# Graph attention and mixture of experts on eight cores: stack halves by transfers within SBUF, one copy moved to ScalarE, and two steps reordered

## The chip, the cores and the metric

The kernel runs on all eight cores of one Trainium2 chip. Each core computes one batch of 1024 rows of 128 features; the cores do not talk to each other, and all run the same program. The time is that of the slowest core, in microseconds. A core has TensorE (PE in the profile), VectorE (DVE), ScalarE (ACT), GpSimd (POOL) and SyncE (SP); here every transfer is issued by SP.

## The reference

```python
x = x + gnn(layernorm(x), adj, ...)
x = x + ffn(layernorm(x), ...)
# gnn, 4 heads of 32 features:
q = heads(x @ Wq.T + bq);  k = heads(x @ Wk.T + bk);  v = heads(x @ Wv.T + bv)
scores = clip(q k / sqrt(32), -10, 10)          # 1024 x 1024 per head
scores = where(adj == 0, -10, scores)
attn = softmax over each chunk of 128 keys;  ctx = sum over the 8 chunks of attn @ v
out = layernorm(ctx @ Wo.T + bo + x) * gamma + beta
# ffn: 8 experts, top 2 by the gate, hidden 256, relu; weighted sum of the experts
```

## The kernel before, in words

Keys lie on partitions. The attention loop has 16 chunks, `g` = 0 to 15: two halves of 512 queries (`qc`), and in each eight chunks of 128 keys (`k`). For each chunk PE computes the scores of heads 0 and 1 (pair 0) and of heads 2 and 3 (pair 1), DVE clips them from above at 0.5 and from below at a bound (`clip`, L931), ScalarE takes the exponential (`exp`, L744), PE sums the probabilities (`sums`, L519) and multiplies with v (`context`, L529), ScalarE forms the reciprocal of the sums (L751, L757), DVE multiplies (`normalise`, L946), and GpSimd adds the chunk to the context (`add_context`, L357). "Scores (0,1)" means chunk 0, pair 1, and so for clip and exp.

The bound holds 0.5 where there is no edge and -0.5 where there is one; it is made from the adjacency in place, two chunks at a time (`make_bound`, "bound i" for chunks 2i and 2i+1): by DVE (L916) for i = 0, 1, 2, 3 and 7 (`BOUND_AT`), by GpSimd (L376) for 4, 5 and 6.

To reach the precision that is wanted, q and k are each split into an upper part, rounded to fp32r by ScalarE (`upper_part`, L727: q_hi, k_hi), and a lower part, the rest, by DVE (`lower_part`, L896: q_lo, k_lo). For each head the four groups of 32 partitions of a stack hold the upper and lower parts of that head's 32 rows, in such an order that one matmul of 128 rows gives the sum of all four products. `stack_q` and `stack_k` hold this for the four heads.

The parts come out of the projections (`project`, L474) with partition p = 32 * head + row. The stacks' first 512 columns are made on PE: `turn_heads` (L489) multiplies the parts with four 0-and-1 matrices per stack, which move each head's 32 rows to all groups, into PSUM; the results are copied to SBUF by ScalarE (L732) and by DVE (L903). The matrices (`turns`, in the trace part of w_lo) are built by GpSimd from `ident` (L398). The second 512 columns go by transfers: `stack_end` (L266 to L275) writes each part to DRAM (`qk_parts`), waits, and reads it back twice into groups of the stack, two loads of 256 KB per part, with the head index now a column index. K's second half is wanted from scores (4,0) on, q's from scores (8,0).

Each engine works down an order written out by hand, with semaphores between the engines. Around the change:
- PE (L573 to L593): projections of q and k, first half; turn_heads(0,0), (1,0), (0,1); scores (0,0); turn_heads(1,1); project(1,1), k's second half, into `pctx[0]`; scores (0,1); scores (1,0); scores (1,1); v's projection in two halves of eight matmuls (L479), the second after k_lo; scores (2,0), ...
- DVE (L1067 to L1090): bound 0, stack copies (0,1), (1,1), out_bias, (0,3), clip (0,0), copy (1,3), clip (0,1), k_lo of the second half, bound 1, clip (1,0), clip (1,1), bound 2, ...
- ScalarE (L781 to L833): stack copies (0,0), (1,0), (0,2), (1,2), exp (0,0), k_hi of the second half, exp (0,1), exp (1,0), ...
- GpSimd: `turns`, the scaling of the query weights in `consts` (L402), then two additions to xn and xall (L411, L413), gate_bias (L424), and the upper and lower parts of the first expert weights, w_hi (L362) and w_lo (L364), four times, then bound 4.
- SP: the loads of x, consts, the first four pieces of the adjacency and w1; k's stack_end; adj 4; q's stack_end; adj 5; adj 6 and 7; w2.

In copy_stack(which, h), 0 stands for q and 1 for k.

Of the kernel before, what the change touches and what calls it, by code (L numbers as in the profile page):

```python
# [79 lines left out]
def build(nc, t):  # L80
    ctx = ExitStack()
    with ctx:
# [130 lines left out]
        s_kept = [[sem(f"s_{n}_{part}_in_dram") for part in ("hi", "lo")] for n in "qk"]  # L213
# [41 lines left out]
        def _(sp):  # L255
# [9 lines left out]
            def stack_end(which, count, done):  # L265

                for lower, ready in enumerate((s_hi, s_lo)):
                    sp.wait_ge(ready, count)
                    sp.dma_start(t["parts"][which, lower], parts[which][lower][:, QC:].bitcast(F32))\
                        .then_inc(s_kept[which][lower], 16)  # L270
                for lower in range(2):
                    sp.wait_ge(s_kept[which][lower], 16)
                    for g in ((lower, lower + 2) if which else (2 * lower, 2 * lower + 1)):
                        sp.dma_start(stack[which][DH * g:DH * (g + 1), :, QC:].bitcast(F32),
                                     t["parts"][which, lower].rearrange("(h r) c -> r h c", h=H)).then_inc(done, 16)  # L275
# [49 lines left out]
        def _(pool):  # L325
# [70 lines left out]
            ident_h = ident[:, :].rearrange("p (h r) -> p h r", h=H)  # L396
# [67 lines left out]
        def _(pe):  # L464
# [29 lines left out]
            def scores(g, pair):  # L494

                qc, k = chunk_of(g)
                if g == 0:

                    pe.wait_ge(s_stA, 2 * pair + 2)
                    pe.wait_ge(s_stD, 2 * pair + 2)  # L500
                else:
                    pe.wait_ge(s_c, 2 * (g - 1) + pair + 1)
# [88 lines left out]
            turn_heads(1, 1)  # L591
            project(1, 1, pctx[0])
            scores(0, 1)  # L593
# [119 lines left out]
        def _(act):  # L713
# [76 lines left out]
            copy_stack(0, 2)  # L790
            def relu(n):
                e = n % E
                act.wait_ge(s_up, n + 1)
                if n >= 2:
                    act.wait_ge(s_m, HC * (n - 1))
                for k in range(HC):
                    act.activation(relu_of(n, k), sc[n % 2][:, k, :], ACT.Relu,  # L797
                                   bias=b1[:, e * HC + k:e * HC + k + 1]).then_inc(s_relu, 1)
# [71 lines left out]
        def _(dve):  # L870
# [205 lines left out]
            copy_stack(0, 3)  # L1076
            for i in range(G):
# [10 lines left out]
                if i == 0:  # L1088
                    lower_part(1, 1, pctx[0], 3)
                if i >= LAG_NORM:  # L1090
                    normalise(i - LAG_NORM)
                if i in BOUND_AT:
                    make_bound(BOUND_AT[i])
                if i == 11:
# [95 lines left out]
```

## Time and profile before

| | us |
|---|---|
| median of 3 runs (136.85 to 136.90) | 136.88 |
| the profiled execution | 136.97 |
| its span, slowest core (core 5); cores 134.3 to 135.2 | 135.2 |
| PE busy | 125.2 (93%) |
| DVE busy | 108.5 (80%) |
| ScalarE busy | 102.0 (75%) |
| GpSimd busy | 92.0 (68%) |

The granted clock of PE is 0.995 to 1.000 of full speed on all cores. The profiled execution takes 1.8 us more than its span. Busy shares are averages over the whole span; the change touches the stretch from 13 to 42 us, where the first scores are made and the attention loop starts. In a timeline a row gives the start, the duration, the instruction with the tile it writes and the tiles it reads, a count, and in brackets the idle time of the engine ahead of it with the instruction that ended it. On DVE an instruction starts up to 0.1 us before the shown end of the one ahead.

### The profile page before, as it was taken

The numbers are of one execution on the slowest core, as the hardware profiler recorded it, in microseconds if no ns is written. First come the engines' busy times: TensorE is split into PE (matmuls) and PEld (weight loads), VectorE is DVE, ScalarE is ACT, GpSimd is POOL, SyncE is SP. The second block draws the span as 40 slices with busy tenths as digits, with TensorE's granted clock in tenths as the row PEclk, the third lists the DMA queues.
The fourth block names the chain that finished last, engine by engine and source line by source line (L and its number), as shares of the span: only waits on it lengthen the run. The fifth ranks groups of instructions, "written<-read, shape, count | busy, mean of one in ns | idle before, by whom it ended". The sixth has DMA issues, their size and how long they took to land.

```text
span 135.2 us, 2134 instructions; the slowest of 8 cores (134.3 to 135.2 us)
## 1 busy us (share of the span) xinstructions
PE 125.2 (93%) x669; PEld 74.0 (55%) x669; DVE 108.5 (80%) x213; ACT 102.0 (75%) x168; POOL 92.0 (68%) x81
## 2 busy tenths in 40 slices
PE   5979968999999999998989999999999999999990
PEld 5946546323333333522334646686788667888860
DVE  1488979999999999999984757599956375989980
ACT  3137665899999997898987299389897399688821
POOL 7220699949449999929946969979969345533570
PEclk9999999999999999999999999999999999999999
DMA  4989836987969950000000001792000006910002
GB/s 113 236 175 339 316 126 184 186 261 178 235 150 250 179 178 1 0 0 0 7 0 0 0 2 14 126 257 78 2 0 0 0 16 170 308 58 0 0 2 78
DMA packets 6555, 14.29 MB, mean 106 GB/s; under 512 B 752, under 2 KB 1408, under 8 KB 6416
## 3 DMA queue, kind: packets, MB, share of 16 engines
q1 hardware_dynamic: 6544, 14.16, 39.5%
q8 instruction: 5, 0.08, 0.2%
q14 instruction: 6, 0.05, 0.2%
HBM read 12.55 MB, written 1.61 MB: 105 GB/s over the span
## 4 chain that ended last, share of the span: by engine, by line
PE 48%; DVE 18%; issue 15%; POOL 12%; ACT 5%; ACTq 0%; POOLq 0%; DVEq 0%
PE scores L637 12%; DVE clipped L931 6%; POOL ctxs L357 6%; PE pden L678 6%; PE misc L571 5%; PE pden L681 3%; PE pctx L678 3%; PE scores L509 2%; PE pden L519 2%; PE pctx L529 2%; DVE st L958 2%; DVE weighted L1121 2%; ACT relu L797 1%; PE scores L489 1%; POOL pick L385 1%
## 5 line engine op out<-in xcount | busy, mean ns | idle before, releaser
L453 POOL TENSOR_TENSOR hid_lo<-weighted,hid_hi 128x512 fp32r<-128x512 f32 x23 | 29.8, 1320 | 13.5 <-ACT hid_hi L805 13.5
L931 DVE SCALAR_TENSOR_TENSOR clipped<-scores,adj 128x1024 f32<-128x1024 f32 x32 | 37.8, 1215 | 1.4 <-PE scores L509 1.2
L744 ACT ACTIVATE probs<-clipped 128x1024 f32<-128x1024 f32 x32 | 33.6, 1054 | 5.7 <-DVE clipped L931 4.9
L357 POOL TENSOR_TENSOR ctxs<-ctxs,part_ctx 128x512 f32<-128x512 f32 x14 | 18.3, 1310 | 10.6 <-DVE part_ctx L946 7.4
L509 PE MATMUL scores<-stack_q,stack_k 128*128 128x512 f32 x64 | 20.3, 427 | 2.7 <-DVE clipped L931 2.3
L509 PEld LDWEIGHTS scores<-stack_q,stack_k 128*128 128x128 f32 x64 | 10.4, 188 | 17.2 <-DVE clipped L931 11.5
L805 ACT ACTIVATE hid_hi<-weighted 128x512 fp32r<-128x512 f32 x32 | 18.5, 638 | 0.0
L529 PE MATMUL pctx<-probs,v 128*32 128x512 f32 x128 | 16.7, 594 | 0.5 <-DVE part_ctx L946 0.5
L519 PE MATMUL pden<-probs,ones 128*32 128x512 f32 x128 | 17.0, 604 | 0.0
L797 ACT ACTIVATE scores<-scores,consts 128x512 f32<-128x512 f32 x22 | 13.7, 666 | 2.9 <-PE scores L637 2.9
L1121 DVE TENSOR_TENSOR weighted<-scores,spread 128x512 f32<-128x512 f32 x22 | 14.0, 679 | 1.8 <-DMA spread<-comb_rows_dram 1.6
L637 PE MATMUL scores<-x_hi,w_hi 128*128 128x512 f32 x32 | 13.3, 415 | 0.3 <-DVE weighted L1121 0.3
L637 PE MATMUL scores<-x_lo,w_hi 128*128 128x512 f32 x32 | 12.6, 393 | 0.0
L637 PE MATMUL scores<-x_hi,w_lo 128*128 128x512 f32 x32 | 12.5, 391 | 0.0
L376 POOL TENSOR_SCALAR adj<-adj 128x1024 f32<-128x1024 int32 x3 | 10.9, 3636 | 1.8 <-DMA adj<-in_adj 1.8
L364 POOL TENSOR_TENSOR w_lo<-w_raw,w_hi 128x512 fp32r<-128x512 f32 x8 | 10.9, 1366 | 0.7
L1129 DVE TENSOR_TENSOR hid_lo<-weighted,hid_hi 128x512 fp32r<-128x512 f32 x9 | 10.3, 1158 | 0.7 <-ACT hid_hi L805 0.7
L757 ACT ACTIVATE rden<-lnden 128x512 f32<-128x512 f32 x16 | 10.0, 623 | 0.1
L571 PE MATMUL misc<-ident 128*128 128x128 f32 x42 | 8.1, 372 | 1.6 <-POOL ident L391 1.6
L529 PEld LDWEIGHTS pctx<-probs,v 128*32 128x32 f32 x128 | 3.9, 110 | 10.5 <-issue 7.8
L946 DVE TENSOR_TENSOR part_ctx<-pctx,rden 128x512 f32<-128x512 f32 x14 | 9.5, 680 | 0.0
L571 PEld LDWEIGHTS misc<-ident 128*128 128x128 f32 x42 | 7.6, 278 | 3.3 <-issue 1.7
(165 smaller groups left out, 210.3 us busy)
## 6 DMA issues: line engine op xcount, KB each, us to landing
adj<-in_adj SPq DMA_DIRECT2D x8, 512.0 KB, 7.3
spread<-comb_rows_dram SPq DMA_DIRECT2D x12, 256.0 KB, 6.0
w_raw<-in_w SPq DMA_DIRECT2D x1, 1024.0 KB, 13.6
stack_k<-qk_parts SPq DMA_DIRECT2D x4, 256.0 KB, 4.3
stack_q<-qk_parts SPq DMA_DIRECT2D x4, 256.0 KB, 5.0
w_raw<-in_w SPq DMA_DIRECT2D x4, 256.0 KB, 8.8
xall<-in_x SPq DMA_DIRECT2D x2, 256.0 KB, 3.9
out_dram<-lnden SPq DMA_DIRECT2D x4, 128.0 KB, 3.9
```

The lines of the kernel that those rows point to most:

```text
L357: pool.tensor_tensor(ctxs[qc][:, :], ctxs[qc][:, :], part_ctx[g % 2][:, :], ALU.add).then_inc(s_add, 1)
L453: pool.tensor_tensor(hid[n % HIDS][1][:, k, :], act_m[n % HIDS][:, k, :], hid[n % HIDS][0][:, k, :].bitcast(F32), ALU.subtract).then_inc(( ...
L509: q = pe.matmul(sc[pair][:, i, :], stack[1][:, h, P * k:P * (k + 1)], stack[0][:, h, QC * qc:QC * (qc + 1)], start=True, stop=True)
L519: q = pe.matmul(pden[DH * h:DH * (h + 1), :], ones[:, :], probs[g % 3][:, h, :], start=True, stop=True)
L529: q = pe.matmul(pctx[g % 2][DH * h:DH * (h + 1), :], v[:, k, DH * h:DH * (h + 1)], probs[g % 3][:, h, :], start=True, stop=True)
L571: pe.matmul(misc[:, 0:P], ident[:, :], ident[:, :], start=True, stop=True)
L637: q = pe.matmul(sc[n % 2][:, k, :], w[:, e, cols], x[:, :], start=(at == 0), stop=(at == 2))
L744: act.activation(probs[g % 3][:, heads, :], clipped[g % 2][:, heads, :], ACT.Exp, scale=-CLIP / HALF)\
L797: act.activation(relu_of(n, k), sc[n % 2][:, k, :], ACT.Relu, bias=b1[:, e * HC + k:e * HC + k + 1]).then_inc(s_relu, 1)
L805: act.activation(hid[n % HIDS][0][:, k, :], act_m[n % HIDS][:, k, :], ACT.Copy).then_inc(s_hh, 1)
L931: dve.scalar_tensor_tensor(out=clipped[g % 2][:, heads, :], in0=sc[pair][:, :, :], scalar=HALF, in1=bound[:, qc, k, :].unsqueeze(1).to_bro ...
L1121: dve.tensor_tensor(act_m[n % HIDS][:, k, :], relu_of(n, k), weight, ALU.mult)\
```

## The change

- SP: for each part the write to DRAM and the wait for it are gone. The two loads per part read the part's second 512 columns in SBUF and write the stack's groups.
- For that the rows of q's and k's weights and biases are reordered on the host, so that a part has partition p = 4 * row + head; the matrices that turn the first half are built from `ident` with the same order.
- ScalarE copies stack q, head 3, behind head 2; DVE no longer does.
- PE does scores (0,1) ahead of project(1,1). The semaphore counts that the first scores wait for are adapted.
- DVE makes bound 1 ahead of k_lo of the second half.

```diff
                 for lower, ready in enumerate((s_hi, s_lo)):
                     sp.wait_ge(ready, count)
-                    sp.dma_start(t["parts"][which, lower], parts[which][lower][:, QC:].bitcast(F32))\
-                        .then_inc(s_kept[which][lower], 16)
-                for lower in range(2):
-                    sp.wait_ge(s_kept[which][lower], 16)
                     for g in ((lower, lower + 2) if which else (2 * lower, 2 * lower + 1)):
                         sp.dma_start(stack[which][DH * g:DH * (g + 1), :, QC:].bitcast(F32),
-                                     t["parts"][which, lower].rearrange("(h r) c -> r h c", h=H)).then_inc(done, 16)
+                                     parts[which][lower][:, QC:].bitcast(F32)).then_inc(done, 16)
...
-            ident_h = ident[:, :].rearrange("p (h r) -> p h r", h=H)
+            ident_h = ident[:, :].rearrange("p (r h) -> p h r", h=H)
...
-                    pe.wait_ge(s_stA, 2 * pair + 2)
-                    pe.wait_ge(s_stD, 2 * pair + 2)
+                    pe.wait_ge(s_stA, (2, 5)[pair])
+                    pe.wait_ge(s_stD, (2, 3)[pair])
...
             turn_heads(1, 1)
+            scores(0, 1)
             project(1, 1, pctx[0])
-            scores(0, 1)
...
             copy_stack(0, 2)
+            copy_stack(0, 3)
...
             output_bias()
-            copy_stack(0, 3)
             for i in range(G):
                 clip(i, 0)
...
-                if i == 0:
-                    lower_part(1, 1, pctx[0], 3)
                 if i >= LAG_NORM:
                     normalise(i - LAG_NORM)
                 if i in BOUND_AT:
                     make_bound(BOUND_AT[i])
+                if i == 0:
+                    lower_part(1, 1, pctx[0], 3)
...
+    by_row = lambda w: np.asarray(w).reshape(H, DH, -1).swapaxes(0, 1).reshape(D, -1)
...
-            [cols(L0_gnn_bq)] + [np.asarray(w).T for w in (L0_gnn_Wq, L0_gnn_Wk, L0_gnn_Wv, L0_gnn_Wo)]
-            + [cols(L0_gnn_bk), cols(L0_gnn_bv), cols(L0_ffn_b1), np.asarray(L0_ffn_Wg)], axis=1)),
+            [by_row(L0_gnn_bq)] + [np.asarray(w).T for w in (by_row(L0_gnn_Wq), by_row(L0_gnn_Wk), L0_gnn_Wv, L0_gnn_Wo)]
+            + [by_row(L0_gnn_bk), cols(L0_gnn_bv), cols(L0_ffn_b1), np.asarray(L0_ffn_Wg)], axis=1)),
```

## Rows read from the trace of the kernel before

**Rows 1.** The chain of waits, 11 to 34 us: start, length, what.
```profile
14.57 0.68 DVE stack_q L903
```

**Rows 2.** The timeline of DVE on core 5, 14 to 29 us.
```profile
15.31 1.22 DVE L931 SCALAR_TENSOR_TENSOR clipped<-scores,adj 128x1024 f32<-128x1024 f32 x1
16.45 0.68 DVE L903 TENSOR_SCALAR stack_k<-pden 128x512 fp32r<-128x512 f32 x1
18.01 1.23 DVE L931 SCALAR_TENSOR_TENSOR clipped<-scores,adj 128x1024 f32<-128x1024 f32 x1 [0.88 <-PE scores L509]
19.15 0.74 DVE L896 SCALAR_TENSOR_TENSOR k_lo<-pctx,consts,k_hi 128x512 fp32r<-128x512 f32 x1
19.81 0.93 DVE L916 TENSOR_SCALAR adj<-adj 128x1024 f32<-128x1024 int32 x1
20.66 2.33 DVE L931 SCALAR_TENSOR_TENSOR clipped<-scores,adj 128x1024 f32<-128x1024 f32 x2
22.92 1.44 DVE L916 TENSOR_SCALAR adj<-adj 128x1024 f32<-128x1024 int32 x1
...
27.67 1.22 DVE L931 SCALAR_TENSOR_TENSOR clipped<-scores,adj 128x1024 f32<-128x1024 f32 x1 [0.32 <-PE scores L509]
```

**Rows 3.** The timeline of DVE on core 2, the same stretch.
```profile
17.82 1.23 DVE L931 SCALAR_TENSOR_TENSOR clipped<-scores,adj 128x1024 f32<-128x1024 f32 x1 [0.88 <-PE scores L509]
...
19.62 0.68 DVE L916 TENSOR_SCALAR adj<-adj 128x1024 f32<-128x1024 int32 x1
...
27.25 1.23 DVE L931 SCALAR_TENSOR_TENSOR clipped<-scores,adj 128x1024 f32<-128x1024 f32 x1 [0.32 <-PE scores L509]
```

**Rows 4.** The timeline of PE on core 5, 14 to 32 us.
```profile
14.49 0.70 PE L509 MATMUL scores<-stack_q,stack_k 128*128 128x512 f32 x2
...
15.97 1.02 PE L474 MATMUL pctx<-xT,consts 128*128 128x512 f32 x2
17.27 1.15 PE L509 MATMUL scores<-stack_q,stack_k 128*128 128x512 f32 x4 [0.28 <-DVE stack_k L903]
...
19.86 1.95 PE L479 MATMUL pctx<-consts,xT 128*128 128x128 f32 x16
...
29.42 0.72 PE L509 MATMUL scores<-stack_q,stack_k 128*128 128x512 f32 x2
30.74 0.73 PE L509 MATMUL scores<-stack_q,stack_k 128*128 128x512 f32 x2 [0.60 <-DVE clipped L931]
```

**Rows 5.** The timeline of ScalarE on core 5, 15 to 19 us.
```profile
15.94 0.60 ACT L732 ACTIVATE stack_k<-misc 128x512 fp32r<-128x512 f32 x1 [1.00 <-PE misc L489]
...
17.53 0.67 ACT L727 ACTIVATE k_hi<-pctx,consts 128x512 fp32r<-128x512 f32 x1
```

**Rows 6.** The timeline of GpSimd on core 5, 6 to 34 us.
```profile
6.73 0.42 POOL L402 TENSOR_SCALAR consts<-consts 128x129 f32<-128x129 f32 x1 [2.62 <-DMA consts<-in_consts]
...
17.06 2.39 POOL L413 TENSOR_TENSOR xall<-xall,rows 128x1024 f32<-128x1024 f32 x1
19.39 0.21 POOL L424 TENSOR_TENSOR gate_bias<-rows 128x8 f32<-128x8 f32 x1
19.56 0.63 POOL L362 TENSOR_SCALAR w_hi<-w_raw 128x512 fp32r<-128x512 f32 x1
...
22.54 1.28 POOL L364 TENSOR_TENSOR w_lo<-w_raw,w_hi 128x512 fp32r<-128x512 f32 x1
...
30.32 3.64 POOL L376 TENSOR_SCALAR adj<-adj 128x1024 f32<-128x1024 int32 x1 [1.82 <-DMA adj<-in_adj]
```

**Rows 7.** SP's queue, and the landing times of k's stack loads, core 5.
```profile
20.41 3.55 SPq L274 DMA_DIRECT2D stack_k<-qk_parts  x4
...
DMA to landing us min/median/max: 3.2/4.3/5.8
```

**Rows 8.** The timeline of PE on core 1, 28 to 32 us.
```profile
29.63 0.70 PE L509 MATMUL scores<-stack_q,stack_k 128*128 128x512 f32 x2 [0.41 <-DMA stack_k<-qk_parts]
30.48 0.73 PE L509 MATMUL scores<-stack_q,stack_k 128*128 128x512 f32 x2 [0.15 <-DVE clipped L931]
```

## What I expected before the change was timed

> **What bounds the kernel now.** I read the chain of waits first, then the timeline of each engine over the hand-over from the projections to the attention loop (13 to 35 us), then the same stretch on other cores, and last the transfers. The chain passes from 14.57 us to 23 us almost wholly through DVE: the stack copy at 14.57 is on it [rows 1], then clip (0,0) at 15.31, a stack copy, scores (0,1) on PE, clip (0,1) at 18.01, k_lo at 19.15, bound 1 at 19.81 and the two clips behind it [rows 2]. From clip (1,1) on it is on PE, which has work without a break until scores (3,0): clip (3,0) at 27.67 starts 0.32 us after DVE is free, and PE ended that wait [rows 2]. So DVE has 0.32 us to spare between clip (1,1) and clip (3,0), and none before. The last place where PE waits for DVE is scores (4,1), 0.60 us at 30.74 [rows 4]; behind it PE runs without a gap for some twenty us. What is saved or lost on DVE before clip (1,1) therefore goes through to the end one for one. A pair of cores shows that: on core 2 bound 1 took 0.68 us instead of 0.93, and clip (3,0) came 27.25 - 17.82 = 9.43 us after clip (0,1) instead of 27.67 - 18.01 = 9.66 [rows 2, 3]. The 0.25 us of bound 1 arrived as 0.23.
>
> Bound 1 was longer on core 5 because it stood still while GpSimd worked from SBUF. It ended at 20.74, 0.55 us after GpSimd's w_hi (19.56 + 0.63 = 20.19); bound 2 ended at 24.36, 0.54 us after w_lo (22.54 + 1.28 = 23.82) [rows 2, 6]. I read this as: DVE's bound starts when the GpSimd instruction that is running ends, and needs 0.55 us from there; free of it, it takes 0.68.
>
> **The stack copy (0,3), from DVE to ScalarE.** On DVE it is one instruction of 0.68 us at 14.57, and on the chain [rows 1]. But clip (0,0) behind it also needs scores (0,0), which PE starts at 14.49 [rows 4], behind the four stacks of heads 0 and 1; the copies of these are not moved. Clip (0,1) started 0.74 us after scores (0,1) did (18.01 - 17.27), so clip (0,0) can start at 14.49 + 0.74 = 15.23 instead of 15.31: a gain of 0.08. The gain could be nothing: DVE's next instruction usually starts 0.08 before the shown end of the one ahead (clip (0,0) ends at 16.53, the copy behind it starts at 16.45), so without another wait the clip would have started at 14.57 + 0.60 = 15.17; by that it was waiting for PE already. I take 0.08, from the nearest row, and keep 0 as the other end. ScalarE gets one instruction of 0.60 us. Its copy (0,2) ends at 14.94, and its next, stack k (2), starts at 15.94 after 1.00 us of waiting for PE [rows 5]: the new copy lies at 14.94 to 15.54, and costs nothing. If that cover were gone it would delay stack k (2), exp (0,0) and k_hi; only k_hi could reach the chain, and it has cover of its own (below).
>
> **Scores (0,1) ahead of k's second projection.** Scores (0,1) started at 17.27, 0.28 us after PE was free, and waited for DVE's stack k (3), 16.45 + 0.68 = 17.13 [rows 2, 4]. The projection at 15.97 to 16.99 was done in that wait [rows 4], so scores (0,1) gain nothing by going first. They come 0.08 earlier with clip (0,0), at 17.19; clip (0,1) at 17.93. What the order costs is on the projection: from 15.97 to behind the scores, 17.19 + 0.45 (four score matmuls take 1.15 us, two 0.70) = 17.64, and with its 1.02 us to 18.66. Queued behind it on PE are scores (1,0), which end by 17.64 + 1.02 + 0.70 = 19.36, and clip (1,0) is due at 20.6. ScalarE's k_hi (0.67 us) moves from 17.53 to about 18.7, ending at 19.4 [rows 5]. Exp (0,1) behind it waits for clip (0,1) until 19.2 and becomes some 0.2 us later; ScalarE then waits for clip (1,0), which ends after 21.7, so there is room for it.
>
> **Bound 1 ahead of k_lo.** Both are on DVE between clip (0,1) and clip (1,0), and their sum counts in full: 0.66 from k_lo's start to bound 1's, and 0.85 from there to clip (1,0) at 20.66 (19.15, 19.81 and the two clips' start) [rows 2]. The order puts bound 1 at 19.15 - 0.08 = 19.07. There GpSimd is in its addition to xall, until 17.06 + 2.39 = 19.45 [rows 6]. Bound 1 then ends at 19.45 + 0.55 = 20.00, and k_lo can start 0.08 ahead of that, at 19.92, with k_hi there since 19.4. So bound 1 costs 0.85 again: it leaves one GpSimd instruction and meets another. Its ends: untouched, 0.68 - 0.08 = 0.60 (a gain of 0.25, as on core 2 [rows 3]); and, if gate_bias (to 19.60) and w_hi (to 20.19) both get in front of it, 20.19 + 0.55 - 0.08 - 19.07 = 1.59, a loss of 0.74 [rows 6]. I take 0.85, since DVE would be the one waiting when the addition ends, and no row of before shows a bound passed over twice. K_lo then ends at 20.6. PE wants it for the second half of v's projection, eight of the 16 matmuls that take 1.95 us at 19.86 [rows 4]; the first eight cover it until about 20.8. If that is short, it costs PE the difference, in front of scores (2,0) at 21.92.
>
> The shift of GpSimd behind this (gate_bias and w_hi wait until 20.0, so w_lo of the second piece starts some 0.2 us later) can lengthen bound 2 by as much. That is inside the 0.32 us of DVE ahead of clip (3,0) [rows 2], so I cost it at nothing; beyond 0.32 it costs one for one.
>
> **The transfers.** Four writes to DRAM and the waits for them go (two for k, two for q); eight loads of 256 KB remain, of the same rows of 2 KB into the same 32 partitions, now read from SBUF. For k they were issued from 20.41 to 23.96 and landed 3.2 to 5.8 us after issue [rows 7], at the latest near 29.3. Now two go at k_hi (19.4) and two at k_lo (20.6); the last is issued by about 21.5. Scores (4,0) want them at 29.4. Where they were late, core 1, scores (4,0) waited 0.41 us and (4,1) still had 0.15 us to spare behind it [rows 8]: this wait cost nothing there, so its going gives nothing. A load within SBUF is in no row of before. Its landing is bounded below by 0 and I take 3.2 to 5.8, as from DRAM; the upper end is where it begins to cost: from 21.5 to 29.4 plus the 0.60 us that (4,1) waits anyway, 8.5 us. Adj 4 follows on SP's queue and comes 2 to 3 us earlier. GpSimd had waited 1.82 us for it at 30.32 and the bound that it makes from it is first read by clip (8,0), four chunks after scores (4,0) [rows 6]; so nothing is gained. Q's loads have ten us of room. The Trainium skill ("SBUF — State Buffer", on the DMA port swizzle) says that 32 partitions reach half of the 16 DMA ports, 189 GB/s for 1 MiB. As an estimate by that page k's four loads take 5.5 us and about 2 us of fixed cost, from 19.5 to 27: in time too, and the sum would be the same; no row here shows it.
>
> **The layout.** Head by row on the host costs nothing on the chip. GpSimd's three instructions that build the turning matrices now read ident with a step of four elements. They lie ahead of the scaling of the query weights at 6.73, which waits 2.62 us for consts [rows 6]. That is the room: below it the cost is nothing, and I take that. Beyond that, only what passes 2.62 us would count.
>
> **Sum.** -0.08 (clip (0,0)) + 0 (order on PE) + 0 (bound 1, 0.85 for 0.85) + 0 (transfers) = -0.08. The profiled execution took 136.97 (span 135.2 on core 5, 1.8 around it), so 136.89; the median of the runs shown, 136.88, lies 0.09 below the profiled one, so 136.8 for the median.
>
> **Rivals.**
> B, DVE's relief counts in full. The copy (14.57 to 15.17, 0.60 us with the overlap) was on the chain, and DVE is the engine that sets the pace there. It would need scores (0,0) to be ready by 14.6, and the trace shows them running until 15.19 [rows 4]. Time: 136.88 - 0.60 = 136.3.
> C, bound 1 meets GpSimd worse than before. Place: between clip (0,1) and k_lo. Price: 1.59 instead of 0.85, less the 0.08, +0.66: 137.5. It decides from the second GpSimd instruction that gets in front; one alone, gate_bias, costs 0.15 and ends at 136.95. For it: bounds lose up to 1.44 - 0.68 = 0.76 by such meetings now [rows 2]. Against: each ended 0.55 us after the first instruction in front of it.
> D, bound 1 is free of GpSimd, 0.25 less: 136.55. It would need the addition to xall to end by 19.07 or not to hold DVE at all; w_hi and w_lo did hold it.
> E, the loads within SBUF are slow: over 8.5 us from issue to landing each us costs one at scores (4,0), so 137.8 at 9.5 us. Against: 5.8 us at most from DRAM, with the adj load beside them.
>
> **Chances.** My forecast 0.60, B 0.15, D 0.08, C 0.12, E 0.05. A measurement of this kernel can tell about 0.2% from no change, 0.27 us: 136.61 to 137.15 is "same". My forecast's own range is 136.6 to 137.05, of its 0.60 I give 0.52 to same, 0.05 to faster and 0.03 to slower. Faster 0.05 + 0.15 + 0.08 = 0.28, same 0.52, slower 0.20. The range that holds 8 in 10 runs from B to short of C: 136.2 to 137.2 (B, D and my forecast hold 0.83).
>
> **What would show it.** In the changed kernel's DVE timeline: clip (0,0) within 0.1 us of scores (0,0)'s end with DVE idle some 0.6 us ahead of it, released by PE; scores (0,1) still released by DVE's stack copy; bound 1 of about 0.93 us, ending 0.55 us behind the addition to xall; clip (3,0) released by PE; scores (4,0) with no wait for a transfer; GpSimd's bound 4 without its 1.8 us. Wrong if clip (1,1) moves against clip (0,0) by over 0.15 us, if k_lo waits for k_hi, if PE waits ahead of v's second half, or if a stack load takes over 8 us.

## The result: slower by 0.2%, where no change was forecast

The changed kernel takes 137.12 us at the median (136.92 to 137.37, 13 runs), the kernel before 136.88 (136.66 to 137.04, 13 runs). The ratio is 1.0019, 95% interval [1.0012, 1.0027]: a loss of 0.24 us between the medians. A second measurement later gave 1.0009 [1.0001, 1.0018]. Ratios here leave out executions in which cores ran at a lower clock and those that took over 1.5% more than the fastest; medians keep them. The forecast was 136.8, which is 0.08 faster and was called no change. The time lies inside the wide range (136.2 to 137.2), outside the forecast's own (136.6 to 137.05), and on the other side of the kernel before.

The profiled execution of the changed kernel took 137.12 us; its slowest core has a span of 135.3 us. These are the rows of core 2, which answer to [rows 2] line by line. DVE first (start us, length us, engine and line, operation, tiles, shapes, number, idle time before and what ended it):

```profile
15.32 1.23 DVE L927 SCALAR_TENSOR_TENSOR clipped<-scores,adj 128x1024 f32<-128x1024 f32 x1 [0.77 <-PE scores L504]
...
18.03 1.22 DVE L927 SCALAR_TENSOR_TENSOR clipped<-scores,adj 128x1024 f32<-128x1024 f32 x1 [0.88 <-PE scores L504]
19.17 0.82 DVE L912 TENSOR_SCALAR adj<-adj 128x1024 f32<-128x1024 int32 x1
19.91 0.74 DVE L892 SCALAR_TENSOR_TENSOR k_lo<-pctx,consts,k_hi 128x512 fp32r<-128x512 f32 x1
20.57 2.34 DVE L927 SCALAR_TENSOR_TENSOR clipped<-scores,adj 128x1024 f32<-128x1024 f32 x2
22.84 1.66 DVE L912 TENSOR_SCALAR adj<-adj 128x1024 f32<-128x1024 int32 x1
...
27.40 1.21 DVE L927 SCALAR_TENSOR_TENSOR clipped<-scores,adj 128x1024 f32<-128x1024 f32 x1
```

Clip (0,0) did not come earlier: it starts 0.82 us after scores (0,0) (15.32 - 14.50), as on core 5 of before (15.31 - 14.49, [rows 2, 4]), with 0.77 us of idle time ahead of it. Bound 1 stands at 19.17 and takes 0.82, bound 2 takes 1.66 instead of 1.44, and clip (3,0) at 27.40 has no idle time ahead of it, where there were 0.32 us before. The other engines of the same core, in the same columns, PE to 31 us, then ScalarE, GpSimd and SP's queue:

```profile
14.50 0.70 PE L504 MATMUL scores<-stack_q,stack_k 128*128 128x512 f32 x2
...
17.29 0.70 PE L504 MATMUL scores<-stack_q,stack_k 128*128 128x512 f32 x2 [1.14 <-DVE stack_k L899]
17.83 1.02 PE L469 MATMUL pctx<-xT,consts 128*128 128x512 f32 x2
...
30.35 1.17 PE L504 MATMUL scores<-stack_q,stack_k 128*128 128x512 f32 x4 [0.95 <-DMA stack_k<-k_lo]
...
18.88 0.69 ACT L722 ACTIVATE k_hi<-pctx,consts 128x512 fp32r<-128x512 f32 x1 [1.25 <-PE pctx L469]
...
17.06 2.38 POOL L408 TENSOR_TENSOR xall<-xall,rows 128x1024 f32<-128x1024 f32 x1
19.39 0.66 POOL L419 TENSOR_TENSOR gate_bias<-rows 128x8 f32<-128x8 f32 x1
...
22.66 1.28 POOL L359 TENSOR_TENSOR w_lo<-w_raw,w_hi 128x512 fp32r<-128x512 f32 x1
...
32.43 3.64 POOL L371 TENSOR_SCALAR adj<-adj 128x1024 f32<-128x1024 int32 x1 [3.81 <-DMA adj<-in_adj]
...
19.60 1.27 SPq L269 DMA_DIRECT2D stack_k<-k_hi  x2
20.91 1.27 SPq L269 DMA_DIRECT2D stack_k<-k_lo  x2
22.23 0.60 SPq L262 DMA_DIRECT2D adj<-in_adj  x1
```

The new wait is the one at 30.35: scores (4,0) wait 0.95 us for k_lo's transfer. It is 0.80 to 0.95 us on six of the eight cores; the other two have none. The page's DMA issues give the transfers' time to landing (KB each, median us), and a window of each kernel shows the rate (the columns are busy us and instructions of PE, PEld, DVE, ACT and POOL, then the granted clock, the DMA engines' share, GB/s):

```profile
stack_k<-k_hi SPq DMA_DIRECT2D x2, 256.0 KB, 4.9
stack_k<-k_lo SPq DMA_DIRECT2D x2, 256.0 KB, 7.8
...
22.00:24.00 2.00, 1.61 (x6) 0.81 (x6) 2.00 (x2) 2.00 (x3) 1.92 (x3) 1.00 1.08 131
```

The rate stays at 130 to 139 GB/s up to 28 us. The kernel before, core 5, in the same window:

```profile
22.00:24.00 2.00, 1.60 (x5) 0.89 (x6) 2.00 (x2) 2.00 (x3) 1.92 (x3) 1.00 0.83 201
```

### The profile page after: what moved, and what is told of

Read it like the earlier page. It is cut to its first block, busy times and chain, and to the rows that moved or that the text cites. A ratio compares the mean times of both kernels' runs of the same rounds, so it can differ in the third digit from the quotient of the medians.

```text
span 135.3 us, 2130 instructions; the slowest of 8 cores (134.2 to 135.3 us)
## 1 busy us (share of the span) xinstructions
PE 124.9 (92%) x669; PEld 74.3 (55%) x669; DVE 108.4 (80%) x212; ACT 102.3 (76%) x169; POOL 92.7 (68%) x81
## 4 chain that ended last, share of the span: by engine, by line
PE 46%; issue 15%; POOL 12%; DVE 12%; DMA 6%; ACT 5%; SPq 1%; ACTq 0%; POOLq 0%; DVEq 0%
PE scores L632 12%; DMA stack_k<-k_lo 6%; POOL ctxs L352 6%; PE pden L673 6%; PE misc L566 5%; PE pden L676 3%; PE pctx L673 3%; DVE clipped L927 2%; DVE st L954 2%; DVE weighted L1116 2%; PE scores L504 2%; PE pden L514 1%; ACT relu L793 1%; PE pctx L524 1%; PE pctx L469 1%
## 5 line engine op out<-in xcount | busy, mean ns | idle before, releaser
L1124 DVE TENSOR_TENSOR hid_lo<-weighted,hid_hi 128x512 fp32r<-128x512 f32 x9 | 10.8, 1210 | 0.7 <-ACT hid_hi L801 0.6
```

## The experiments

**How they are compared.** Each kernel has its ratio to the kernel before on the same chip. As a mark inside the trace I use how long after the start of clip (0,0) the first result of the output projection (the first `res` of DVE) starts. It lies behind the whole stretch in question and is free of the start-up, which differs by up to 1 us between cores. Before has two values of it: 40.59 to 40.62 on the five cores where bound 1 met GpSimd, 40.37 on the three where it took 0.68. On these three GpSimd was still waiting for the expert weights (`w_raw`) when bound 1 started, so that w_hi was not in its way; core 2:

```profile
19.77 1.01 POOL L362 TENSOR_SCALAR w_hi<-w_raw 128x512 fp32r<-128x512 f32 x1 [0.36 <-DMA w_raw<-in_w]
```

On the other five w_hi started 0.24 to 0.25 us before bound 1. Which of the two a core gets hangs on when that transfer lands. The changed kernel has marks of 40.48 to 40.66. A mark says nothing of what comes behind it, so time and mark are both given.

**The parts, one at a time.** Onto the kernel before went the transfers alone (SBUF loads, order of rows, strided ident):

```diff
-                    sp.dma_start(t["parts"][which, lower], parts[which][lower][:, QC:].bitcast(F32))
...
-                    sp.wait_ge(s_kept[which][lower], 16)
...
-                                     t["parts"][which, lower].rearrange("(h r) c -> r h c", h=H)).then_inc(done, 16)
+                                     parts[which][lower][:, QC:].bitcast(F32)).then_inc(done, 16)
```

> The kernel before, with the stack loads within SBUF (and the row order that they need) as the only change. Late-transfer theory: the four loads of k move at some 134 GB/s, 1.05 MB in about 8 us, but here k_hi is ready at 18.2 and k_lo at 19.9, one us earlier than in the changed kernel, so the last lands near 28.5 to 29, scores (4,0) wait 0 to 0.3 us, inside the 0.60 us that scores (4,1) wait anyway; time 136.8 to 136.95, no change. Rival, slow transfers cost by themselves (GpSimd's bound 4, later loads): time 137.1 as in the changed kernel, although scores (4,0) do not wait.

Measured: 136.91 against 136.77, 1.0009 [1.0000, 1.0018]. No core waited for a transfer at scores (4,0). The landing took 4.2 to 7.8 us, and the mark stood at 40.61 to 40.64 on five cores. On two it was 40.73 and 40.80, with a bound 1 of 1.07 and 1.04 us instead of 0.93: w_hi started later there, 0.10 to 0.13 us before the bound, and ended later with it. The transfers are no gain, and by themselves hardly a loss.

Everything but the transfers (the copy and the two orders of the change, with the loads through DRAM as before):

> The changed kernel with the stack halves by way of DRAM as before. k_hi and k_lo are still late (19.5, 20.6), and the way by DRAM adds 2.2 us of writing, so the last of k's loads is issued at about 24.3 and lands at 28.6 to 30. Late-transfer theory: scores (4,0) wait 0 to 0.7 us instead of 0.95, time 136.75 to 137.0. Rival, the order of bound 1 and k_lo is what costs (the bound now always meets GpSimd's addition): time 137.1, unchanged by the way of the transfers.

Measured: 137.22 against 136.77, 1.0026 [1.0014, 1.0038]: three executions at 136.68 to 136.77 and nine at 137.04 to 137.45. So the loss is there without a single load within SBUF, and larger than the expectation allowed. The profiled execution is one of the three (136.75) and shows only that one core, with 0.86 us of waiting for a transfer and a bound 2 of 1.73, has the mark at 40.82.

The changed kernel with k's second projection back in front of scores (0,1):

```diff
+            project(1, 1, pctx[0])
             scores(0, 1)
-            project(1, 1, pctx[0])
```

> The changed kernel with k's second projection back ahead of scores (0,1). k_hi is ready at 18.2 instead of 19.6, so its two loads are through when k_lo comes at 20.6. Late-transfer theory: the last load lands near 28.5, the wait of scores (4,0) is gone or under 0.3 us, time 136.75 to 136.85 (0.1 below before). Rival, the order of bound 1: 137.1, as the changed kernel.

Measured: 136.86, 1.0010 [1.0000, 1.0019]. The wait for the transfer is gone on all cores (landing 4.2 to 7.1), the mark is 40.55 to 40.60 on seven. The order on PE is what makes k_hi, and with it the loads, late. The time is not clear of the changed kernel's (1.0019 and 1.0009), so the wait's going is seen in the rows and not in the ratio.

Bound 1 ahead of k_lo alone:

```diff
-                if i == 0:
-                    lower_part(1, 1, pctx[0], 3)
                 if i >= LAG_NORM:
                     normalise(i - LAG_NORM)
                 if i in BOUND_AT:
                     make_bound(BOUND_AT[i])
+                if i == 0:
+                    lower_part(1, 1, pctx[0], 3)
```

> The kernel before with bound 1 ahead of k_lo as the only change. Late-transfer theory: bound 1 costs 0.75 to 0.85 us in either place; k_lo is 0.7 us later and the way by DRAM with it, so scores (4,0) may wait 0 to 1 us, of which 0.60 is free: 136.8 to 137.1. Rival, the order itself costs: on cores where the bound was free of GpSimd (0.68 us) it is now 0.83, 0.15 us slower there, 137.0 to 137.1 with no wait at scores (4,0).

Measured: 136.85, 1.0003 [0.9994, 1.0012]; bound 2 took 1.66, the mark is 40.56 to 40.59. By itself the order costs nothing, as the prediction had it. Core 2, PE and DVE:

```profile
26.03 1.20 PE L509 MATMUL scores<-stack_q,stack_k 128*128 128x512 f32 x4
...
27.28 1.23 DVE L931 SCALAR_TENSOR_TENSOR clipped<-scores,adj 128x1024 f32<-128x1024 f32 x1
```

Clip (3,0) still starts 1.25 us after scores (3,0), and the idle time ahead of it shrank from 0.32 to 0.11 us (bound 3 ended at 27.17).

The stack copy on ScalarE alone, and later once more on another chip:

```diff
             copy_stack(0, 2)
+            copy_stack(0, 3)
             def relu(n):
...
             output_bias()
-            copy_stack(0, 3)
             for i in range(G):
```

> The kernel before with stack copy (0,3) on ScalarE as the only change. All theories: clip (0,0) starts 0 to 0.08 us earlier against scores (0,0), time within 0.1 us of before. Were DVE's 0.60 us worth their length, it would be 0.6 faster.

> The stack copy (0,3) on ScalarE alone, again: 0.9983 of before if the earlier measurement holds; 1.0000 if it was chance.

Measured: 136.68, 0.9983 [0.9973, 0.9993], and 136.61 against 136.81, 0.9986 [0.9976, 0.9996]. One part of the change is a gain of 0.2 us, where I had expected 0.1 at most. Its DVE rows, core 2 of the repeat, ScalarE's q_hi, and the two scores of PE:

```profile
14.55 1.23 DVE L932 SCALAR_TENSOR_TENSOR clipped<-scores,adj 128x1024 f32<-128x1024 f32 x1 [0.76 <-PE scores L509]
...
25.80 0.80 DVE L917 TENSOR_SCALAR adj<-adj 128x1024 f32<-128x1024 int32 x1
26.52 1.21 DVE L932 SCALAR_TENSOR_TENSOR clipped<-scores,adj 128x1024 f32<-128x1024 f32 x1
27.88 0.75 DVE L897 SCALAR_TENSOR_TENSOR q_lo<-misc,consts,q_hi 128x512 fp32r<-128x512 f32 x1 [0.15 <-ACT q_hi L727]
...
27.17 0.68 ACT L727 ACTIVATE q_hi<-misc,consts 128x512 fp32r<-128x512 f32 x1
...
25.66 1.19 PE L509 MATMUL scores<-stack_q,stack_k 128*128 128x512 f32 x4
...
29.81 0.73 PE L509 MATMUL scores<-stack_q,stack_k 128*128 128x512 f32 x2 [0.44 <-DVE clipped L932]
```

Before, on core 5, the same rows are these:

```profile
26.43 1.19 PE L509 MATMUL scores<-stack_q,stack_k 128*128 128x512 f32 x4
...
26.55 0.80 DVE L916 TENSOR_SCALAR adj<-adj 128x1024 f32<-128x1024 int32 x1
...
28.81 0.74 DVE L896 SCALAR_TENSOR_TENSOR q_lo<-misc,consts,q_hi 128x512 fp32r<-128x512 f32 x1
...
27.92 0.68 ACT L727 ACTIVATE q_hi<-misc,consts 128x512 fp32r<-128x512 f32 x1
```

Scores (3,0) start 11.12 us after clip (0,0) in before (26.43 - 15.31) and 11.11 in this kernel (25.66 - 14.55): DVE's relief ahead of clip (0,0) moved nothing. But clip (3,0) starts 1.24 us behind these scores in before (27.67 - 26.43, [rows 2]), and 0.86 behind them here (26.52 - 25.66), as soon as DVE has done bound 3. That is 0.39 us earlier against clip (0,0), 11.97 instead of 12.36. Only 0.17 of it arrive. Behind clip (3,0), and ahead of clip (3,1), DVE makes q_lo, and that needs ScalarE's q_hi, whose place has not moved: it ends 13.30 us after clip (0,0) here and 13.29 before (27.17 + 0.68 - 14.55, 27.92 + 0.68 - 15.31). In before q_lo came 0.21 us behind that, held by clip (3,0); here it comes 0.03 behind it, at 13.33 instead of 13.50, and waits 0.15 us for ScalarE. Scores (4,1) come 15.26 us after clip (0,0) instead of 15.43 (30.74 - 15.31, [rows 4]): the same 0.17 us, which is about the gain that was timed. On the cores where bound 1 took 0.68, q_hi is early, and the mark gains about 0.4; but the slowest core is one of the others.

What held clip (3,0) in before is open. In the three profiles with the copy on DVE (before, the transfers alone, bound 1's order alone) it starts 1.24 to 1.27 us after scores (3,0) on all 24 cores, whatever DVE did ahead of it; in the kernels without the copy it can start after 0.84. The trace puts the wait down to PE, but PE was no faster here.

**The parts on top of the copy.** The next three ran on the chip that gave 0.9986 for the copy alone. Each is the copy's edit and one other of those shown above: bound 1's order, PE's order, the transfers.

> The kernel before with the stack copy (0,3) on ScalarE and bound 1 ahead of k_lo; transfers and the order on PE as before. Theory 1, bound 1's new place is what undoes the copy's gain (bound 2 becomes 1.66 us instead of 1.44, and the slack ahead of clip (3,0) that should hide it went with the copy): about 136.85 to 136.9 where the copy alone gives 136.7; scores (4,1) 0.13 to 0.17 us later against clip (0,0) than with the copy alone. Rival, the order costs nothing: 136.7, as the copy alone.

Measured: 136.82, 1.0000 [0.9991, 1.0009]. Core 2, DVE and then ScalarE:

```profile
18.68 0.84 DVE L917 TENSOR_SCALAR adj<-adj 128x1024 f32<-128x1024 int32 x1
...
22.36 1.66 DVE L917 TENSOR_SCALAR adj<-adj 128x1024 f32<-128x1024 int32 x1
...
26.93 1.21 DVE L932 SCALAR_TENSOR_TENSOR clipped<-scores,adj 128x1024 f32<-128x1024 f32 x1
28.29 0.75 DVE L897 SCALAR_TENSOR_TENSOR q_lo<-misc,consts,q_hi 128x512 fp32r<-128x512 f32 x1 [0.15 <-ACT q_hi L727]
...
27.58 0.68 ACT L727 ACTIVATE q_hi<-misc,consts 128x512 fp32r<-128x512 f32 x1
```

Clip (3,0) is 12.09 us after clip (0,0) (26.93 - 14.84), where the copy alone has 11.97 (26.52 - 14.55). That is not what costs: q_lo still waits 0.15 us for q_hi. The longer bound 2 delays clips (2,0) and (2,1), ScalarE's exponentials of them and q_hi behind these, which now ends 13.42 us after clip (0,0) instead of 13.30, and q_lo starts at 13.45 instead of 13.33. With the copy alone, bound 1 was free of GpSimd on four of the eight cores, and there the mark is 39.95 to 40.26 against 40.44 to 40.46 on the others; with the order it met the addition to xall on all eight, 40.56 to 40.69. The order takes the whole gain of the copy.

> The kernel before with the stack copy (0,3) on ScalarE and scores (0,1) ahead of k's second projection; transfers and the order on DVE as before. If the order on PE costs nothing by itself (my first sum), 136.7, as the copy alone. Rival: k_hi is 1.3 us later, k_lo may wait for it on DVE (it is due 0.66 us earlier than in the changed kernel, where bound 1 stands in front): up to 0.3 us more ahead of clip (1,0), so 137.0, and k_hi's load late.

Measured: 137.00, 1.0012 [1.0003, 1.0021]: the rival was right. Core 2:

```profile
19.58 0.75 DVE L897 SCALAR_TENSOR_TENSOR k_lo<-pctx,consts,k_hi 128x512 fp32r<-128x512 f32 x1 [0.35 <-ACT k_hi L727]
20.25 0.68 DVE L917 TENSOR_SCALAR adj<-adj 128x1024 f32<-128x1024 int32 x1
```

DVE waits 0.35 us for k_hi. It gets part of that back in a bound 1 of 0.68, and the mark is 40.65 or 40.66 on four cores where the copy alone has 40.44; on two more, where bound 1 took 0.79 and 1.13, it is 40.76 and 41.07. The order on PE needs bound 1 in front of k_lo, which covers this wait; that cover is what the other order was worth.

> The kernel before with the stack copy (0,3) on ScalarE and the second halves by transfers within SBUF; both orders as before. The transfers alone moved the time by 0.0009 and no scores waited for them: 136.75 to 136.8 if that and the copy's gain add up. Rival: the transfers undo the gain, 136.9 or more, with a wait for a transfer in scores (4,0).

Measured: 136.78, 0.9997 [0.9989, 1.0006]; no wait for a transfer, the mark 40.41 to 40.45 on five of the six cores where bound 1 met GpSimd, as with the copy alone. On the sixth bound 1 took 1.09 us and the mark is 40.62: w_hi started late there as on the two cores above. Otherwise the transfers cost nothing up to that mark, yet the ratio is 0.0011 above the copy's. Behind the last matmul the mean over the cores is 3.29 us instead of 3.15. Over all profiles it is 3.18 to 3.29 with these transfers and 3.12 to 3.22 without. The two overlap, so it is not shown that the remainder of some 0.1 us lies there.

**What the late loads cost.** All of the change but the transfers once more:

> All of the change but the transfers, again. Theory: k_hi is 1.3 us later by the order on PE, so k's loads are issued late, and on one core in eight scores (4,0) wait for them beyond the 0.85 us that are free there; the slowest core then sets 137.2: two groups of times again, ratio 1.002 to 1.003. Rival: the order on PE costs nothing once bound 1 stands in front of k_lo, and the second group was chance: 136.8, ratio 1.000.

Measured: 136.97, 1.0017 [1.0004, 1.0029]. There were no two groups this time: eleven executions took 136.76 to 137.32, and the profiled one was the slowest, 137.83. PE of its core 5, the slowest:

```profile
31.01 1.16 PE L509 MATMUL scores<-stack_q,stack_k 128*128 128x512 f32 x4 [1.56 <-DMA stack_k<-qk_parts]
```

Five of the eight cores of this run waited, and they give the price of the wait. Mark against wait for the transfer: 40.57 at 0.74, 40.55 at 0.68, 40.70 at 1.01, 40.76 at 1.06, 41.31 at 1.56. Up to about 0.85 us it costs nothing, from there one for one (1.56 - 0.85 = 0.71, and 41.31 - 40.57 = 0.74). What makes one core wait so much longer than the others isn't shown. The changed kernel fits this: core 5, with a wait of 0.81 us, has its mark at 40.57, core 2, with 0.95, at 40.66.

Then the transfers themselves: first k's loads from DRAM at the same time and into the same 32 partitions (they read k's first columns, which were written there ahead of time), then from SBUF into all 128 partitions. Both kernels leave wrong values in the stacks, and serve for the times alone.

```diff
-                                     parts[which][lower][:, QC:].bitcast(F32)).then_inc(done, 16)
+                                     (t["parts"][lower].rearrange("(r h) c -> r h c", h=H) if which
+                                      else parts[which][lower][:, QC:].bitcast(F32))).then_inc(done, 16)
```

> The changed kernel, but k's four stack loads read from DRAM what was written there early (k's first columns instead of the second, so the output is not the reference's); same destination, same row length, same moment of issue (two at k_hi, two at k_lo). If the source in SBUF makes the loads slow: landing 3 to 5 us after issue instead of 4.9 and 7.8, no wait at scores (4,0), and GpSimd waits less for adj 4. If the destination (32 partitions) makes them slow: landing as in the changed kernel, 5 and 8 us, and a wait of 0.8 to 0.95 at scores (4,0).

```diff
-                        sp.dma_start(stack[which][DH * g:DH * (g + 1), :, QC:].bitcast(F32),
+                        sp.dma_start(stack[which][:, g, QC:].bitcast(F32),
```

> The changed kernel, but each stack load writes 128 partitions of one head's columns instead of 32 partitions of four heads (the same bytes, rows of 2 KB, from the same source; what the stacks hold is wrong). If the destination makes them slow: landing 3 to 5 us after issue. If the source in SBUF or the path within SBUF does: 5 and 8 us as in the changed kernel, with the same 130 GB/s between 22 and 28 us.

> The changed kernel with wide destinations (each stack load writes 128 partitions of one head instead of 32 partitions of four heads, so what the stacks hold is wrong), now timed: everything else is as in the changed kernel, but k's loads land by 26. Late-transfer theory: 0.2 to 0.3 us faster than the changed kernel, at before's time or 0.05 below. Rival, the order of the steps on PE and DVE costs: as slow as the changed kernel.

Measured: 136.73 and 136.76 (one run each), and for the wide destination in the timed run 136.95, 1.0006 [0.9996, 1.0016]. The windows, core 2, first the loads from DRAM, then the wide destination:

```profile
22.00:24.00 2.00, 1.60 (x5) 0.67 (x4) 2.00 (x3) 2.00 (x4) 1.92 (x3) 1.00 1.08 255
```

```profile
20.00:22.00 2.00, 2.00 (x15) 1.54 (x13) 2.00 (x3) 0.71 (x2) 1.92 (x3) 1.00 0.86 333
```

At a full share of the DMA engines 255 GB/s arrive in 32 partitions from DRAM and 131 from SBUF; where the same tiles of SBUF are spread over all partitions it is 333, at a share of 0.86. The slow case needs both, SBUF as source and 32 partitions as destination. With the wide destination no core waited for a transfer, and the kernel was still not faster than before, nor the 0.2 to 0.3 us faster than the changed one that I had expected. The changed kernel again, on the same chip as the wide one:

> The changed kernel unchanged, for its time on the same chip as the next three and for a second profile. Late-transfer theory: 0.2 to 0.3 us over before, as in the first timing, with scores (4,0) waiting 0.8 to 1 us for stack k on most cores. Rival, the first timing was a matter of chance: the ratio to before is 1.000.

Measured: 136.98 against 136.81, 1.0009 [1.0001, 1.0018], scores (4,0) waiting 0.84 to 0.92 us on all eight cores. Against the 1.0006 of the wide destination that is 0.04 us, inside both intervals: where no core goes far beyond 0.85 us, the late loads cost next to nothing.

**A version that is faster in most executions.** If bounds lose time by standing behind GpSimd's additions, bound 1 can go where DVE waits anyway, into the gap that the copy leaves ahead of clip (0,0):

```diff
-BOUND_AT = {0: 1, 1: 2, 2: 3, 10: 7}
+BOUND_AT = {1: 2, 2: 3, 10: 7}
...
             output_bias()
+            make_bound(1)
             for i in range(G):
```

> The kernel before with the stack copy (0,3) on ScalarE and bound 1 made in the gap that this leaves on DVE ahead of clip (0,0); transfers by DRAM, k's projection ahead of scores (0,1), k_lo straight behind clip (0,1). Bound 1 (0.6 to 0.85 us) leaves the stretch between clip (0,1) and clip (1,0), so clip (3,0) comes 0.75 us earlier against clip (0,0). Late-transfer theory: scores (4,0) are then due 0.75 us earlier, at 28.6, while k's loads land as before at 28 to 29.3, so they wait 0 to 0.7 and scores (4,1) are due 0.6 later anyway: 136.1 to 136.4, against 136.0 if transfers never bind. Rival, PE sets the pace in the loop whatever comes before: time as before, 136.8.

> The kernel before with the stack copy (0,3) on ScalarE and bound 1 in DVE's gap ahead of clip (0,0), again: 0.9939 of before if the first measurement holds (136.0 to 136.2); rival, that it was a matter of the chip: 0.997 to 0.998, what the copy alone gives.

Measured: 136.11, 0.9939 [0.9919, 0.9958], and 0.9935 [0.9918, 0.9952]. Core 0 of the first:

```profile
14.29 0.68 DVE L917 TENSOR_SCALAR adj<-adj 128x1024 f32<-128x1024 int32 x1
15.14 1.22 DVE L932 SCALAR_TENSOR_TENSOR clipped<-scores,adj 128x1024 f32<-128x1024 f32 x1 [0.16 <-PE scores L509]
```

Bound 1 fits with 0.16 us to spare, and bound 2 takes 0.89. The gain has a reservation. In the repeat, three of seven executions took 139.7 to 140.2 us, each with one core of 137.8 to 138.4 us at a mean clock of 0.974 or 0.975 and the others at 135.2 or less; the ratio leaves these out, and the median over all seven is 136.91, no faster than before. None of the three was profiled. But one such execution of the next kernel was, with bound 1 in the same place and the transfers of the change: 140.16 us, its core 5 at 138.4 us and 0.975. Core 5, GpSimd, DVE and PE, then a window:

```profile
14.08 2.38 POOL L406 TENSOR_TENSOR xn<-xn,out_bias 128x1024 f32<-128x1024 f32 x1 [6.58 <-DVE out_bias L906]
...
14.16 2.85 DVE L912 TENSOR_SCALAR adj<-adj 128x1024 f32<-128x1024 int32 x1 [0.26 <-DMA adj<-in_adj]
16.93 1.21 DVE L927 SCALAR_TENSOR_TENSOR clipped<-scores,adj 128x1024 f32<-128x1024 f32 x1
...
18.89 1.24 PE L504 MATMUL scores<-stack_q,stack_k 128*128 128x512 f32 x4 [2.53 <-DVE stack_k L899]
...
22.00:24.00 2.00, 2.00 (x11) 2.00 (x10) 2.00 (x3) 1.19 (x2) 1.92 (x3) 0.50 1.08 130
```

In this place bound 1 needs its piece of the adjacency 5 us sooner, and here it waited 0.26 us for the piece to land. GpSimd's addition to xn, which otherwise starts 0.26 us behind bound 1, got in front, and bound 1 stood still through it: it ended 0.55 us behind the addition (14.08 + 2.38 = 16.46, and 17.01). Clip (0,0) came some 2 us late, PE had nothing to do for 2.53 us, and from 20 to 26 us the granted clock was 0.50 (1.2 of 2.4 GHz); together that is the 4 us. That the three executions of the repeat are the same event is not shown, only that cores and clock look alike.

The profiled execution of the repeat (136.91) shows a second weak spot: core 5 waits in PE's output projection for GpSimd:

```profile
54.46 1.13 PE L541 MATMUL misc<-consts,ctxs 128*128 128x128 f32 x8 [1.31 <-POOL ctxs L357]
```

GpSimd waited there for adj twice, 2.33 us ahead of bound 4 and 0.89 us ahead of bound 5, and the additions to ctxs stand behind them in its order. The marks are 39.45 to 40.04 on six cores of this profile, 0.5 us and more ahead of before's slowest, and the transfers of adj are not earlier. Two tries to bring the loads forward in it failed, one with the change's transfers, one with these for the upper parts only:

```diff
+                    if lower:
+                        sp.dma_start(t["parts"][which], parts[which][1][:, QC:].bitcast(F32)).then_inc(s_kept[which], 16)
+                        sp.wait_ge(s_kept[which], 16)
...
```

> As the run before this one, but with the loads within SBUF. k_hi is ready at 18.2 and k_lo at 19.9, 1.05 MB at some 134 GB/s take about 8 us from 18.9, so the last lands near 27.7: scores (4,0) wait 0 to 0.3. Late-transfer theory: 136.0 to 136.3, no slower than by DRAM. Rival, loads within SBUF cost by themselves: 0.15 to 0.3 slower than the run before this one.

> The early bound (bound 1 in DVE's gap ahead of clip (0,0), 0.6 to 0.7 us faster than before by DRAM transfers, unchanged by transfers within SBUF), now with the upper parts' loads within SBUF, straight at k_hi, and the lower parts' by DRAM. Late-transfer theory: the upper loads (0.5 MB at 130 GB/s) end near 23, the lower ones, after 2.2 us of writing, near 26.5, so scores (4,0) do not wait on any core and the time is 0.1 to 0.3 below the all-DRAM version: 135.7 to 136.0. Rival, any load within SBUF into 32 partitions holds the others up: 136.2 to 136.8.

Measured: with all loads within SBUF 136.78, 0.9999 [0.9973, 1.0025], and with the lower parts through DRAM and the upper within SBUF 139.95, 1.0227 [1.0206, 1.0248]. Four of the twelve executions of the first, 138.95 to 150.18 us, are not in its ratio; the one shown above is among them. In both adj 4 came later: GpSimd waited 4.4 to 5.1 us for it on seven cores of the first, and 6.05 us on the slowest core of the second, where SP issued it only at 25.7. There GpSimd waited another 1.75 us ahead of bound 5, and the marks are 41.95 to 43.77.

## Why the prediction was wrong, by its own steps

The time came out 0.24 us above before, where 0.08 below was forecast. That it lies inside the wide range is luck: a gain larger than foreseen hides part of two losses that were put at nothing.

**The stack copy, -0.08.** Mis-sized, and at the wrong place. Clip (0,0) moved by nothing (the other end of that term): it starts 0.82 us after its scores in both kernels, and the 0.74 of clip (0,1) did not carry over to it. The gain is 0.17 to 0.2 us, behind clip (3,0). The prediction took the 0.32 us ahead of clip (3,0) [rows 2] for DVE's slack behind PE. With the copy gone the wait went too, at an unchanged time of the scores. Its cover on ScalarE held: the stack k (2) behind the copy starts at 15.95, against 15.94 [rows 5].

**Bound 1, 0.85 for 0.85.** Right in its mechanism. It met the addition to xall and ended 0.55 us behind it (19.17 + 0.82 = 19.99, against 17.06 + 2.38 = 19.44), and k_lo started at 19.91, where 19.92 was forecast. Since bound 1 itself started at 19.17 and not at 19.07, the price is 0.74 and not 0.85. What the forecast didn't weigh: the meeting is now sure, as the addition to xall waits for no transfer, where before it hung on w_raw's landing, happened on five cores of eight, and the other three had the bound for 0.68. That cost nothing in time, since the slowest core decides.

**Bound 2, "inside the 0.32 us of DVE", costed at nothing.** This is the step that failed. The lengthening came as foreseen (1.66 instead of 1.44, 0.22 us), since gate_bias took 0.66 beside bound 1 and w_lo started later with it (22.66 instead of 22.54, [rows 6]); bound 2 again ended 0.56 us behind w_lo. Clip (1,0) came 0.09 us sooner than before, so 0.13 of it are left for clip (2,0). The prediction followed them along DVE alone, to the idle time ahead of clip (3,0). They go another way, through ScalarE: its exponentials of chunk 2 and q_hi behind them are 0.13 us later, and DVE's q_lo needs q_hi. With the copy on DVE that way had some 0.18 us of cover (q_lo came 0.21 behind q_hi, and can come 0.03 behind it). The copy's move took this cover, and now the 0.13 count in full. The two terms were summed as if they were independent; the runs show they are not. Order alone 1.0003, copy alone 0.9983 and 0.9986, both 1.0000.

**Scores (0,1) ahead of the projection, 0.** Right in its rows: released by DVE's stack copy (1.14 us, at 17.29), no gain, k_hi at 18.88 for the predicted 18.7. As a cost of nothing it failed too. It missed what follows over the transfers: k_hi's go out from 19.60 and k_lo's from 20.91, which leaves them no reserve against scores (4,0), and without the other order DVE itself waits for k_hi (0.35 us in the kernel with the copy and this order).

**The transfers, 0, landing 3.2 to 5.8 us.** Wrong in size: 4.9 and 7.8 at the median, 8.6 at most, and 8.5 was named as the price's threshold. That is rival E at its edge, 0.1 us on the slowest cores and not its 0.9: it had the right place. The forecast's reason against it was the 5.8 us from DRAM, with the adj load beside them. A load from another kind of memory is another operation, and its row couldn't bound it from above. The Trainium skill ("SBUF — State Buffer", on the DMA port swizzle) gives 189 GB/s for one transfer of 1 MiB into 32 partitions; the trace, with several loads of 256 KB in flight, has 131 to 139 GB/s within SBUF, and 255 from DRAM, so it does not agree, on either side, and the measured rates decide. "Adj 4 follows 2 to 3 us earlier" was wrong in sign: it was issued earlier (22.23) but landed behind the slow loads, and GpSimd's wait rose from 1.82 to 3.81 us. No wait of DVE or PE for it is seen, for the reason given: bound 4 is read four chunks later.

**The layout, 0.** Right: nothing of it reached the path up to the attention loop; the three instructions take 2.08 us instead of 1.25, and the wait for consts behind them fell from 2.62 to 1.81.

**The account.** Copy -0.2 (two measurements), bound order +0.2 (1.0000 against 0.9986, 0.13 of it in the rows), which is before again. What is left, +0.1 to 0.25 us, goes with the order on PE: with it 1.0026 and 1.0017, without it 1.0000 in the kernels that load from DRAM. The one profile that shows where is that of 137.83 us: the late load on the slowest core. The profiles of the changed kernel itself place only 0.04 us of its loss, at the mark. The transfers on top of the order add nothing that was measured (1.0019 and 1.0009), but they share its bottleneck. Without the order on PE, the changed kernel still measured 1.0010, and with the wide destination 1.0006, so some 0.1 us may go with the transfers in the one or the other way; no row shows it. Of the signs named in advance, four spoke against the forecast: scores (4,0) waited for a transfer, a stack load took over 8 us, clip (3,0) was not released by PE, and GpSimd's wait ahead of bound 4 grew.

## What to carry to other kernels

An idle time ahead of one instruction covers only what arrives by that engine. Before a delay is costed at nothing, follow it through every engine that the delayed instruction feeds, here ScalarE, to where they meet again, and compare the arrivals there. The cover may also be the very thing that another part of the change removes: before two parts are summed, ask whether one is hidden in what the other takes away, and try the parts alone. An order that makes an engine free also sets when the transfers behind it start; on eight cores the slowest decides, so a wait that is free on seven has to be priced on the eighth. A transfer whose source changes its kind (DRAM to SBUF) has no row in the old trace, and the probability of it being slow should not be drawn from the old one's landing times. An instruction that is moved forward also meets its inputs earlier: one that never waited for its transfer may wait there, and then lose its turn to another engine.

## What the runs showed of the hardware

A DMA within SBUF from 128 into 32 partitions moves 131 to 139 GB/s at a full share of the 16 engines, half of what the same destination takes from DRAM (255), while the same source into 128 partitions reaches 333. DVE's bound and GpSimd hold each other up in both directions: the bound ends 0.54 to 0.56 us after the GpSimd instruction in front of it, and stood 2.85 us behind an addition of 2.38; gate_bias, 0.21 us in [rows 6], took 0.66 when it met bound 1. After PE had been idle for 2.53 us, its granted clock was 0.50 (1.2 of 2.4 GHz) from 20 to 26 us. And a wait of 0.32 us that the trace put down to PE vanished when an instruction 12 us earlier left DVE's program, with PE's times unchanged; what it was is open.
